# Two graph branches with a layer norm on eight cores: the rows of a tile are dealt to other partitions

## The diff under test

For tiles 4 to 30 the source of the load gets a third dimension. Before, partition p took row p of the tile. Now partition 2a+b takes row 64b+a: partitions 0, 1, 2, 3 take rows 0, 64, 1, 65. Tiles 0 to 3 keep their order, as their rows also go to `x_own`, whose partitions are those of the result; tile 31 (`first` and `second`) keeps it too. The destination and the bytes are as before, and nothing else is edited.

```diff
                 if i < FULL:
-                    sp.dma_start(raw[:, i % RAW, :], full[i]).then_inc(raw_landed[i % RAW], 16)
+
+                    source = full[i] if i < CT else full[i].rearrange("(k a) c -> a k c", k=2)
+                    sp.dma_start(raw[:, i % RAW, :], source).then_inc(raw_landed[i % RAW], 16)
                 else:
```

## What the kernel has to compute

```python
def _cxin_conv(x, a, eps, W, b):          # x: 4096 x 128, a: 4096 x 4096
    ax = a @ x
    h = ax + (1.0 + eps[0]) * ax
    for i in range(3):
        h = relu(h @ W[i].T + b[i])
    return h

out1 = _cxin_conv(x, adj, eps1, W1, b1)
out2 = _cxin_conv(x2, adj, eps2, W2, b2)
merged = concatenate((out1, out2), axis=1)
result = layernorm(x + merged @ Wm.T + bm)   # over the last axis, eps 1e-5
```

## The kernel as it stood

| | before |
|---|---|
| time, median of 3 runs | 64.69 us (64.34 to 65.24) |
| profiled execution: its own time | 64.55 us |
| profiled execution: span of the page's core | 62.7 us |
| PE busy | 57.3 us (91%) |
| DVE busy | 46.3 us (74%) |
| ACT busy | 36.2 us (58%) |
| DMA packets | 5620, 13.49 MB, mean 215 GB/s |
| raw<-in_full | 31 loads of 384 KB, 11.0 us from issue to landing |

### Profiler output for the unedited kernel

How to read it: one execution, slowest core, us unless ns; L and a number is a source line. 1 busy time by engine, 2 the same in 40 slices (tenths; PEclk the granted TensorE clock), 3 DMA queues, 4 the chain that set the end, 5 groups by cost and what they waited for, 6 DMA issues and landing times.

```text
span 62.7 us, 845 instructions; the slowest of 8 cores (62.2 to 62.8 us)
## 1 busy us (share of the span) xinstructions
PE 57.3 (91%) x255; PEld 44.3 (71%) x255; DVE 46.3 (74%) x115; ACT 36.2 (58%) x83; POOL 8.0 (13%) x17
## 2 busy tenths in 40 slices
PE   5969999989999999999999999999999899999600
PEld 1313478576888888888888888888888588999500
DVE  0002687498999899589999799996699575878750
ACT  5402033333696974469966579986590857981840
POOL 1012355222300700000009100000000000000000
PEclk9999999999999999999999999999999999999999
DMA  0599999899999999999999999999400000000013
GB/s 0 165 233 263 251 316 300 235 306 324 355 269 369 357 349 308 288 326 305 284 341 347 327 300 353 348 301 318 175 17 0 0 0 0 10 0 0 0 63 105
DMA packets 5620, 13.49 MB, mean 215 GB/s; under 512 B 624, under 2 KB 1520, under 8 KB 5616
## 3 DMA queue, kind: packets, MB, share of 16 engines
q1 hardware_dynamic: 5616, 13.44, 69.2%
HBM read 13.18 MB, written 0.26 MB: 214 GB/s over the span
## 4 chain that ended last, share of the span: by engine, by line
PE 71%; DMA 15%; DVE 3%; SPq 3%; ACT 2%; issue 1%; DVEq 0%; ACTq 0%
PE ps_ax L462 59%; DMA raw<-in_full 15%; PE ps_g L497 3%; SPq L157 3%; PE ps_z L486 2%; PE ps_ax L497 1%; PE ps_z L487 1%; PE ps_z L488 1%; ACT hi L218 1%; DVE y_out L448 1%; ACT h_first L227 1%; PE ps_ax L511 1%; DVE h_lo L336 1%; ACT y_out L300 1%; PE ps_z L511 1%
## 5 line engine op out<-in xcount | busy, mean ns | idle before, releaser
L218 ACT ACTIVATE hi<-raw 128x512 fp32r<-128x512 f32 (+1 forms) x31 | 18.5, 596 | 10.5 <-DMA raw<-in_full 10.5
L322 DVE TENSOR_TENSOR lo<-raw,hi 128x512 fp32r<-128x512 f32 x31 | 22.0, 708 | 0.6
L462 PE MATMUL ps_ax<-hi 128*128 128x512 f32 x62 | 20.9, 408 | 0.3 <-ACT hi L218 0.3
L462 PE MATMUL ps_ax<-hi,lo 128*128 128x512 f32 x62 | 19.8, 390 | 0.0
L462 PE MATMUL ps_ax<-lo,hi 128*128 128x512 f32 x62 | 19.7, 389 | 0.0
L316 DVE TENSOR_TENSOR lo<-raw,hi 128x256 fp32r<-128x256 f32 x31 | 14.2, 457 | 2.5 <-ACT hi L216 2.2
L462 PEld LDWEIGHTS ps_ax<-hi 128*128 128x128 f32 x62 | 11.8, 192 | 4.1 <-issue 1.0
L216 ACT ACTIVATE hi<-raw 128x256 fp32r<-128x256 f32 x24 | 10.0, 418 | 7.8 <-DMA raw<-in_full 7.5
L462 PEld LDWEIGHTS ps_ax<-lo,hi 128*128 128x128 f32 x62 | 11.6, 188 | 2.5
L462 PEld LDWEIGHTS ps_ax<-hi,lo 128*128 128x128 f32 x62 | 11.6, 188 | 2.5
L312 DVE CAST hi<-raw 128x256 fp32r<-128x256 f32 x7 | 2.2, 320 | 7.0 <-DMA raw<-in_full 7.0
(11 more groups left out here) (66 smaller groups left out, 37.7 us busy)
## 6 DMA issues: line engine op xcount, KB each, us to landing
raw<-in_full SPq DMA_DIRECT2D x31, 384.0 KB, 11.0
par<-in_params SPq DMA_DIRECT2D x2, 192.0 KB, 9.6
raw<-in_first SPq DMA_DIRECT2D x1, 256.0 KB, 7.9
out<-y_out SPq DMA_DIRECT2D x2, 128.0 KB, 1.7
raw<-in_second SPq DMA_DIRECT2D x1, 128.0 KB, 9.9
par<-in_params SPq DMA_DIRECT2D x1, 128.0 KB, 9.1
par<-in_params SPq DMA_DIRECT2D x1, 68.0 KB, 11.6
```

The lines of the kernel that those rows point to most:

```text
L218: nc.scalar.activation(hi[:, s, cols], raw[:, r, cols], ACT.Copy).then_inc(hi_ready, 1)
L322: nc.vector.tensor_tensor(lo[:, s, A0:], raw[:, r, A0:], hi[:, s, A0:].bitcast(F32), ALU.subtract).then_inc(lo_ready, 1)
L462: return nc.tensor.matmul(ps_ax[b][:], x_part[:, s, x], adj_part[:, s, A0:], start=False, stop=stop)
```

## Forecast, written ahead of the run

Loads of `raw` were taken to bound the first third, then TensorE, nearly in balance. With tiles 0 to 3 unchanged and the load rate likeliest equal within 2%, 0.1 us for lost read order gave 64.8 us, range 63.6 to 66.6.

## Timing with the edit

The edit cost 0.53% of the run time.

| | before | after |
|---|---|---|
| time, median of 20 runs | 64.82 us (64.34 to 67.5) | 65.19 us (64.67 to 65.83) |
| ratio, after to before | | 1.0053, 95% interval 1.0034 to 1.0072 |
| profiled execution: spans of the eight cores | 62.2 to 62.8 us | 62.4 to 63.6 us |
| DMA packets | 5620, 13.49 MB | 5620, 13.49 MB |

The change costs 0.5%, about 0.34 us (0.0053 x 64.82): less than the 2% that the chances speak of, but clear of the noise.

The account below looks back on a forecast made before the run.

Parts of the forecast that it names:

- the chances: Whole kernel: 0.14 for faster by over 2%, 0.62 for within 2%, 0.24 for slower by over 2%.
- 64.8 us was likeliest: Whole kernel: 64.8 us predicted, range 63.6 to 66.6 us, with chance 0.62 for a move within 2%.
- no bytes and no packets are added: Loads of `raw`: a row stays one piece of 3,072 bytes, written to the same set of partitions.
- the longer issue is harmless: Issues of the loads: 0.328 us each, and even doubled by the extra dimension under 1.2 us per tile.
- the read order costs 0.1 us: Reads of the changed loads, two streams 192 KB apart: 0.1 us added for some loss of order.
- the rate stays equal within 2%: Loads behind tiles 0 to 3: likeliest case, rate equal within 2%, moving the end by a few tenths.
- faster loads could return at most 2.1 us: TensorE's lost matmuls: 1.7 us between 8 and 16 us, 0.4 us between 16 and 24; at most about 2.1 us returnable.
- the late loads have time in hand: Late loads: about 1 us in hand, subtracted from the 2.8 us of the slower case.
- loads which take 8% longer would keep TensorE waiting to the end: Scattered reads over 28 changed tiles: 1.3 us or more a tile, 2.8 us less about 1 us, so 66.5 us.

## Review

### Why the prediction was right in its range and small in its term

The main cause of the measured 0.5% is the order in which the loads of tiles 4 to 12 read memory: two streams of rows 192 KB apart instead of one ascending stream, while TensorE still waits for loads. With the change made for those nine tiles alone the kernel took 65.90 us, a ratio to before of 1.0090 (1.0053 to 1.0128); with the same three-dimensional loads for those tiles, but rows in ascending order in memory, 64.89 us and 1.0012 (0.9987 to 1.0038); with the change made for tiles 13 to 30 alone 65.24 us and 0.9989 (0.9957 to 1.0021). Each ratio is to before as measured beside it, since before itself took 64.8 to 65.3 us from one set of measurements to another.

- **That 64.8 us was likeliest, within 63.6 to 66.6 us, and a move within 2%: it held.** Measured were 65.19 us and a ratio of 1.0053 (1.0034 to 1.0072).
- **That no bytes and no packets are added: it held.** 5620 packets and 13.49 MB on both sides.
- **That the longer issue is harmless: it held.** An issue went from 0.328 to 0.535 us. With ten waits put ahead of each load of tiles 4 to 30 (0.33 us ahead of tile 4) and nothing else changed, tile 9 was issued at 6.85 us, later than the 6.60 us of the change, and the kernel took 64.74 us, ratio 0.9992 (0.9969 to 1.0015). SyncE issues the first ten loads by about 7 us, and the last of them is complete at 17.9 us (17.2 before), so the DMA engines have work in hand all that time.
- **That the read order costs 0.1 us: the term was mis-sized, and its sign was luck.** The change cost about 0.34 us. The 0.1 us was put on for "some loss of order" and worked out from no row. Rows scattered 82,944 bytes apart in two-dimensional loads, with issues of 0.328 us, cost too: ratio 1.0035 (1.0006 to 1.0064).
- **That the rate stays equal within 2%: it held for the change, and it was not enough to look at.** Before and changed moved 305.4 and 305.0 GB/s between 8 and 20 us, one execution of each. That equality isn't exact: a kernel with the loads of before and only longer issues moved 310.6. In kernels measured together, loads as in before moved 307.1 GB/s, the streams in tiles 4 to 12 299.4 and the form in ascending order 310.0. TensorE waits for complete tiles, not for bytes. A tile is complete with the last of its 16 landings, and that came 3.91 us after the first for tile 12, against 1.69 us before; it was complete at 22.05 us instead of 21.12. Nor does a late tile 12 alone tell the price: with the form in ascending order it was complete 0.4 to 0.5 us later than with two-dimensional loads measured beside it, at ratios of 1.0025 and 1.0024.
- **That faster loads could return at most 2.1 us: not tested, and read on one core.** The 29 and 35 matmuls (8 to 16 and 16 to 24 us, of 37 possible each) are those of one core. Over all eight the counts are 31.8 and 36.0, which gives about 1.4 us, an estimate at 0.216 us a matmul.
- **That the late loads have time in hand: it held.** From 24 us on TensorE runs 37 matmuls in 8 us before and after, and the change to tiles 13 to 30 alone cost nothing.
- **That loads which take 8% longer would keep TensorE waiting to the end: the mechanism exists, but not in this change.** Loads of 16 groups of 8 rows instead of 64 groups of 2 brought a tile every 1.43 us, more than the 1.3 us that TensorE needs, and the kernel took 73.86 us (ratio 1.1277, 1.1216 to 1.1338). With rows in ascending order that form still took 72.32 us against 65.33, in one run, so there most of the cost is of the form and not of the streams. (The 66.5 us named for this case counted 28 changed tiles; they are 27, which takes 0.1 us off.)

What stays open: whether the three-dimensional form in ascending order has a small cost of its own. Used for tiles 4 to 30 it measured 1.0025 (0.9986 to 1.0064) and 1.0024 (0.9995 to 1.0052), which holds nothing as well as half of the loss. Put together with the 1.0012 of tiles 4 to 12, weighted by their intervals and taken as independent, they give 1.0019 (1.0002 to 1.0036), an estimate: the form may carry about a third of the 0.5%, and the order of reading the rest. ScalarE's start on the finished sums agrees in kind: the form in ascending order moved it by 0.06 and 0.15 us, scattered rows in two-dimensional loads by 0.35 us, and the two streams in tiles 4 to 12 by 0.36 us beyond the form. Also open is why the change of the first nine tiles alone, at 1.0090, came out above the whole change. What inside the memory or the engines makes two streams slower was not tried.

### What to carry to other kernels

When loads and TensorE are nearly in balance, look at when the last share of each tile lands, and when the engine behind the sum starts, not only at GB/s: here a rate that looked equal came with tiles complete 0.4 to 0.9 us later. Compare rates only between kernels measured together, since the time of one kernel moved by 0.8% from one set of measurements to another (64.78 and 65.33 us), and the rate of one kernel by 3% (300.4 and 290.1 GB/s between 4 and 22 us). Only the stretch in which the consumer still waits for loads is sensitive, here tiles 4 to 12 of 32, so an edit of the loads can be tried on those tiles alone. Keep the rows of a load ascending in memory, and time each way of grouping them, since two forms that move the same packets differed by more than a tenth of the time.

### What the runs showed of the hardware that was not expected

- With groups of 8 rows the form of a load mattered more than its addresses. With 16 groups of 8 rows of 3,072 bytes a load took 13.4 us to land with eight streams and 14.1 us in ascending order, against 10.8 us with 64 groups of 2. The issues took as long (0.537 and 0.535 us), and packets and bytes were the same (5620, 13.49 MB).
- The Trainium skill, "DMA: Bandwidth & Descriptors", section "The descriptor swizzle", says that a 128-partition transfer is split so that engine 0 writes partitions 0 to 3 and 32 to 35, each engine thus one port of SBUF. No run here shows which engine wrote which partition. Whether 16 groups of 8 partitions break this split is a guess that was not tested.
- The third dimension adds 0.21 us to an issue once the queue is in its steady state (0.535 against 0.328 us), and none of it shows in the time here.
- Three-dimensional loads of 64 groups of 2 rows in ascending order moved 1% more from 8 to 20 us than two-dimensional loads measured in the same set (314.8 against 310.6 GB/s, and 310.0 against 307.1), and as much from 4 to 22 us (300.4 against 300.2, and 290.1 against 289.3). Yet the kernel was no faster: the last landing of tile 12 came 0.4 and 0.5 us later than with them.
